# Cross-attention and mixture feed-forward on eight cores: evacuations moved between ScalarE and VectorE, y split in halves, the last bases summed by transposes

## The chip, the cores and the metric

The kernel runs on eight cores of one Trainium2 chip, as one program on each. Every core has its own two batches of 128 rows and its own copy of all weights; the cores exchange nothing. The time of a run is that of the slowest core on the device, in microseconds (us); lower is better. On each core five engines work side by side and meet only through semaphores: TensorE (PE; its weight loads are PEld), VectorE (DVE), ScalarE (ACT), GpSimd (POOL) and SyncE (SP, which here only issues DMAs).

## The reference, cut to what matters

```python
x = x + xattn(layernorm(x), ctx, ctx, Wc, bc)
x = x + ffn(layernorm(x), ...)

# xattn: 16 heads in 4 groups, head width 16; keys and values are ctx itself
scores = einsum('bghsd,bgtd->bghst', qh, kh) * 16 ** -0.5
out = einsum('bghst,bgtd->bghsd', softmax(scores), vh) @ Wc.T + bc

# ffn, xt is [T, 256]
topk_p, topk_idx = top_k(softmax(xt @ w_router), 4)        # of 128 experts
basis = silu(xt @ w_gate) * (xt @ w_up)                    # [T, 8, 128]
mix = p / sum(p),  p = amplitudes[..., 0]**2 + amplitudes[..., 1]**2
out = sum over the chosen experts of weight * scale * (mix[expert] @ basis) @ w_down
out = out + (silu(xt @ shared_gate) * (xt @ shared_up)) @ shared_down
```

Per core B = 2 batches, 128 rows and 128 context positions each, model width 256. All is float32.

## The kernel before, in words

`build` writes one instruction list for each engine by hand. Below its helpers, each engine's block is a flat list of calls, and that list is the order in which the engine works; an instruction that waits holds up all that stand behind it on its engine. There is no loop over tiles and no planner. Nearly every step exists for batch 0 and batch 1 (first argument n) and often for two halves (h, p or c).

*Exact products from rounded parts.* Float32 operands are split into a rounded part "hi" and the remainder "lo", and a product is three matmuls: hi·hi, hi·lo and lo·hi. So `q_hi`, `q_lo` and `q_again` (the rounded queries a second time) fill `q_parts`, `k_hi` and `k_lo` fill `k_parts`, `weight_hi(i)` and `weight_lo(i)` split five pieces of the feed-forward weights (0 and 2: gate halves, 1 and 3: up halves, 4: shared), and `y_hi` and `y_lo` split y. These splits are ordinary work of ScalarE, VectorE and GpSimd.

*Attention.* Batch n's rows are normalised (`stats_of` to `q_lo`), queries and keys are transposed on TensorE (`transpose_q`, `transpose_k`) and copied out of PSUM (`evacuate_qT`, `evacuate_kT`). `max_scores` makes all scores once only for their maxima (`maxima` on VectorE, four per batch). The maxima go into a spare column of `q_parts`, which is transposed again (`transpose_q_max`, `evacuate_q_max`), so that `scores` comes out with its maximum subtracted; `exps` on ScalarE makes the probabilities. `values` multiplies them with the context and a column of ones, `evacuate_values` copies that out, `transpose_values` turns it, and `reciprocal` and `divide` normalise it. `transpose_attn`, `evacuate_attnT` and `project` bring it through the projection into y, whose PSUM bank `seed_y` has filled with x plus bias (`add_bias`). A mean of the projection's rows (`mean_projection`, `evacuate_wbar`, `center_projection`, `transpose_projection`) is taken off it beforehand, so that y is already centred. `mean_projection` needs only the weights; 18 matmuls on constants (`keep_warm`) come first of all.

*Feed-forward.* `y_full` copies y out on ScalarE, `y_hi` and `y_lo` split it, and `wide` (L819) makes the three products for one half c of the contraction and one bank of 512 columns: `gate`, `up`, `shared_in`, each called for c = 0 and c = 1, for batch 1's second up half in quarters of 256 columns. They use five PSUM banks in turn (`ORDER`, `bank_read`), so a product waits until the reader of the bank's last content is done. `transpose_x1`, `stats2_of` to `rsqrt2` give the second normalisation; `route`, `copy_logits`, `best_logits`, `mark_four`, `choose`, `transpose_chosen`, `mix_experts` and `weigh` give each row's coefficients for the eight bases. `basis(n, k)` (L1168, VectorE) makes the weighted bases, which are summed: batch 0 on GpSimd (`sum_to_four`, `sum_to_two`, `sum_to_one`), batch 1 partly there and partly on TensorE: `sum_first_half` and `sum_to_one` add bases 0 to 3, `add_45` adds 4 and 5, `add_most` adds both sums, and TensorE transposes that and bases 6 and 7 by matmuls with the identity that add up in one bank. `down_shared` and `down_mixed` give the result, `output(n)` adds x1, and SP stores it.

Lines: L657 warming matmuls, L664 mean projection, L681 and L693 transposes of keys and queries, L706 maximum scores, L720 transposes with the maxima, L735 scores, L754 values, L762 and L768 transposes of values and attention, L785 projection, L801 router, L819 feed-forward products, L879 and L883 the last sums, L900 the mixed down product; ScalarE L453 mean projection, L489 and L494 query copies, L516 value copies, L520 attention copy, L540 weight rounding; VectorE L1035 first query copy, L1040 weight difference, L1055 maxima, L1060 reciprocals, L1075 attention times projection mean, L1088 y's low part; GpSimd L363 weight rounding, L368 weight difference, L385 and L390 `add_45` and `add_most`.

## Time and profile before

| | |
|---|---|
| median of 3 runs (range) | 49.81 us (49.28 to 50.7) |
| the profiled execution | 49.28 us |
| its span on the slowest core, core 4 (all cores) | 47.5 us (46.4 to 47.5) |
| TensorE busy | 42.2 us, 89% of the span, 273 instructions |
| VectorE busy | 34.2 us, 72%, 131 instructions |
| ScalarE busy | 27.7 us, 58%, 66 instructions |
| GpSimd busy | 27.7 us, 58%, 35 instructions |
| the chain that ended last: TensorE, DMA, VectorE, GpSimd | 77%, 8%, 3%, 3% of the span |

The shares are means over stages of different kind. TensorE's busy time counts a matmul to its modelled end, and matmuls overlap, so a full TensorE may still wait a little between two of them; the chain of waits puts such short waits under TensorE as well. The trace is of one execution on core 4, unless a row names another core.

### The profile page before, as it was taken

The page shows a single profiled execution, that of the slowest core. Times are in us where ns is not written, and L with a number is a line of the kernel's source. Part 1 is how long each engine was busy: PE and PEld are TensorE (multiplying, and loading weights), DVE is VectorE, ACT ScalarE, POOL GpSimd, SP SyncE. Part 2 cuts the span into 40 slices and gives each one's busy share as a digit, 9 for nine tenths or more (in the row PEclk, how much of TensorE's full clock was granted, in tenths as well). Part 3 has the DMA queues.
Part 4 walks back from the last instruction along what each step waited for, and adds up shares of the span by engine and source line. Part 5 has one row for each costly group of instructions (what it writes and reads, how often), then busy time and mean ns, then how long its engine had stood idle before and what let it go on. Part 6 is the DMA issues. An engine that isn't in the chain of part 4 may idle for free.

```text
span 47.5 us, 961 instructions; the slowest of 8 cores (46.4 to 47.5 us)
## 1 busy us (share of the span) xinstructions
PE 42.2 (89%) x273; PEld 33.6 (71%) x273; DVE 34.2 (72%) x131; ACT 27.7 (58%) x66; POOL 27.7 (58%) x35
## 2 busy tenths in 40 slices
PE   3999099999899999999999999999999999969700
PEld 2764099969459959775778888588887889939400
DVE  2975479996995896832996099999999798952110
ACT  3900781829999998899965799720554605701000
POOL 3205240535929999999249969805916985885000
PEclk9999999999999999999999999999999999999999
DMA  0393636999889983000000000000000000001102
GB/s 0 108 98 129 122 126 254 407 400 319 153 287 313 266 179 113 11 0 7 0 0 0 0 0 0 0 0 14 0 0 0 0 0 0 0 0 61 49 27 84
DMA packets 3876, 4.19 MB, mean 88 GB/s; under 512 B 800, under 2 KB 2848, under 8 KB 3872
## 3 DMA queue, kind: packets, MB, share of 16 engines
q1 hardware_dynamic: 3872, 4.14, 31.5%
q8 instruction: 2, 0.03, 0.3%
q14 instruction: 2, 0.02, 0.1%
HBM read 3.88 MB, written 0.26 MB: 87 GB/s over the span
## 4 chain that ended last, share of the span: by engine, by line
PE 77%; DMA 8%; DVE 3%; POOL 3%; issue 2%; SPq 1%; ACT 1%; POOLq 0%
PE bank L819 30%; DMA ctx_sb<-in_ctx 8%; PE bank L735 6%; PE bank L706 5%; PE bank L754 5%; PE bank L785 4%; PE bank L693 4%; PE bank L720 3%; PE bank L681 3%; PE bank L664 3%; PE bank L801 2%; PE bank L762 2%; PE bank L895 2%; DVE q_parts L1055 1%; PE bank L778 1%
## 5 line engine op out<-in xcount | busy, mean ns | idle before, releaser
L368 POOL TENSOR_TENSOR w_lo<-w_all,w_hi 128x1024 fp32r<-128x1024 f32 x4 | 10.0, 2510 | 1.3 <-ACT w_hi L540 1.3
L819 PE MATMUL bank<-w_hi,yT_hi 128*128 128x512 f32 (+1 forms) x22 | 9.2, 416 | 0.0
L819 PE MATMUL bank<-w_lo,yT_hi 128*128 128x512 f32 (+1 forms) x22 | 8.2, 374 | 0.0
L819 PE MATMUL bank<-w_hi,yT_lo 128*128 128x512 f32 (+1 forms) x22 | 8.2, 374 | 0.0
L1055 DVE TENSOR_REDUCE q_parts<-bank 128x4 fp32r<-128x512 f32 x8 | 5.5, 691 | 1.1 <-PE bank L706 0.9
L1168 DVE SCALAR_TENSOR_TENSOR bases<-bank,coeff,gated 128x128 f32<-128x128 f32 x16 | 4.7, 343 | 0.1
L819 PEld LDWEIGHTS bank<-w_hi,yT_hi 128*128 128x128 f32 x22 | 4.1, 188 | 0.8 <-issue 0.2
L819 PEld LDWEIGHTS bank<-w_hi,yT_lo 128*128 128x128 f32 x22 | 4.1, 188 | 0.8
L657 PE MATMUL bank<-const-bfloat16-1.0 128*128 128x256 bf16 x18 | 4.0, 414 | 0.8 <-PEq L1355 0.8
L819 PEld LDWEIGHTS bank<-w_lo,yT_hi 128*128 128x128 f32 x22 | 4.2, 190 | 0.4
L505 ACT ACTIVATE probs<-bank 128x512 f32<-128x512 f32 x7 | 4.0, 607 | 0.1
L706 PE MATMUL bank<-kT,qT 128*128 128x256 f32 x16 | 3.9, 341 | 0.1
L363 POOL TENSOR_TENSOR w_hi<-w_all,const-float32-1.0 128x1024 fp32r<-128x1024 f32 x2 | 3.9, 1984 | 0.0
L570 ACT ACTIVATE tanh_g<-bank,rstd 128x512 f32<-128x512 f32 x4 | 2.7, 682 | 1.9 <-PE bank L819 1.9
L657 PEld LDWEIGHTS bank<-const-bfloat16-1.0 128*128 128x128 bf16 x18 | 2.5, 142 | 1.8 <-issue 0.7
L333 POOL TENSOR_TENSOR rstd<-var_eps,neg_half 128x1 f32<-128x1 f32 x2 | 1.2, 598 | 4.3 <-DVE var_eps L1005 4.3
L735 PE MATMUL bank<-q_maxT,kT 128*128 128x256 f32 x16 | 3.6, 319 | 0.0
L394 POOL TENSOR_TENSOR rstd<-var,neg_half 128x2 f32<-128x2 f32 x2 | 1.4, 698 | 3.5 <-DVE var L1104 3.5
L540 ACT ACTIVATE w_hi<-w_all 128x1024 fp32r<-128x1024 f32 x3 | 3.2, 1075 | 0.0
L706 PEld LDWEIGHTS bank<-kT,qT 128*128 128x128 f32 x16 | 2.7, 222 | 0.3 <-issue 0.3
L735 PEld LDWEIGHTS bank<-q_maxT,kT 128*128 128x128 f32 x16 | 2.4, 189 | 0.7 <-ACT q_maxT L494 0.6
L1154 DVE SCALAR_TENSOR_TENSOR gated<-tanh_g,bank 128x512 f32<-128x512 f32 x4 | 2.7, 678 | 0.2 <-ACT tanh_g L570 0.2
(140 smaller groups left out, 104.4 us busy)
## 6 DMA issues: line engine op xcount, KB each, us to landing
w_all<-in_L_ffn_w_gate SPq DMA_DIRECT2D x2, 512.0 KB, 7.8
w_all<-in_L_ffn_w_up SPq DMA_DIRECT2D x2, 512.0 KB, 9.1
rows<-in_x SPq DMA_DIRECT2D x2, 128.0 KB, 3.8
wc_sb<-in_L_xattn_Wc SPq DMA_DIRECT2D x1, 256.0 KB, 5.2
w_all<-in_L_ffn_shared_w_gate SPq DMA_DIRECT2D x1, 256.0 KB, 9.2
w_all<-in_L_ffn_shared_w_up SPq DMA_DIRECT2D x1, 256.0 KB, 10.7
down_sb<-in_L_ffn_shared_w_down SPq DMA_DIRECT2D x1, 256.0 KB, 9.1
out<-out_sb SPq DMA_DIRECT2D x2, 128.0 KB, 1.7
```

Of the source, the lines that this page charges most:

```text
L363: nc.gpsimd.tensor_tensor(piece(w_hi, i), piece(w_all, i), nc.const_aps.tensor(1.0, [P, KC, W], F32), ALU.mult).then_inc(w_hi_done[i], 1)
L368: nc.gpsimd.tensor_tensor(piece(w_lo, i), piece(w_all, i), f32(piece(w_hi, i)), ALU.subtract).then_inc(w_lo_done[i], 1)
L505: nc.scalar.activation(probs[n][v][:, :, :].rearrange("t x s -> t (x s)"), ps_score[v % 2][:, :], ACT.Exp, scale=SCORE_SCALE).then_inc(pro ...
L540: nc.scalar.activation(piece(w_hi, i), piece(w_all, i), ACT.Copy).then_inc(w_hi_done[i], 1)
L570: nc.scalar.activation(tanh_g[half][n][:, :], ffn_bank(n, "gate", half)[:, :], ACT.Tanh, scale=rstd2[n][:, 1:2]).then_inc(tanh_done[n], 1)
L657: nc.tensor.matmul(dst[:, 0:W // 2], ones[:, 0:P], ones[:, 0:W // 2], start=True, stop=True)
L706: t = nc.tensor.matmul(ps_max[p][:, 2 * T * j:2 * T * (j + 1)], qT[n][:, h, 2 * p + j, :], kT[:, n, p, :, :].rearrange("r a t -> r (a t)") ...
L735: t = nc.tensor.matmul(ps_score[p][:, 2 * S * a:2 * S * (a + 1)], kT[:, n, p, a, :], q_maxT[n][:, h, 2 * p:2 * p + 2, :].rearrange("r j s ...
L819: t = nc.tensor.matmul(ffn_bank(n, what, half)[:, 0:width], l[n][:, c, :], r[:, c, col:col + width], start=(c == 0 and i == 0), stop=(c == ...
L1055: nc.vector.tensor_reduce(places[:, p, :, :, 3 * DH], ps_max[p][:, :].rearrange("s (j a t) -> s j a t", a=2, t=T), AX.X, ALU.max).then_inc ...
L1154: nc.vector.scalar_tensor_tensor(out=gated[half][n][:, :], in0=tanh_g[half][n][:, :], scalar=1.0, in1=ffn_bank(n, "gate", half)[:, :], op0 ...
L1168: nc.vector.scalar_tensor_tensor(out=bases[n][:, k, :], in0=src, scalar=coeff[n][:, k:k + 1], in1=gated[half][n][:, i * I:(i + 1) * I], op ...
```

## The change

It moves work between engines, splits some steps and reorders all four lists.

- **ScalarE to VectorE**: batch 1's second query copy, both value copies of batch 0, batch 1's second maximum copy, batch 0's second attention copy, and half of batch 0's y rounding.
- **VectorE to ScalarE**: both roundings of batch 1's queries; ScalarE also makes one of the two second copies of them (`q_again_second`) in place of GpSimd.
- **Weights**: rounding of piece 0 goes from ScalarE to GpSimd, of pieces 1 and 2 from GpSimd to ScalarE; the difference of piece 2 from GpSimd to VectorE.
- **y by halves**: `y_hi(n, c)` and `y_lo(n, c)` for each half c of the contraction with a semaphore each, and every `wide` product waits for its own half only. `gate(0, 1, 0)` is the first product.
- **Last bases**: `add_45` and `add_most` go; TensorE adds up the sum of bases 0 to 3 and bases 4, 5, 6 and 7 by five transposes (`is_transpose=True`). `output(0)` stands behind the last basis.
- **TensorE**: 22 instead of 18 warming matmuls, and two pairs of `bridge` matmuls on constants between the first transposes and scores.
- The top four are kept by setting the other four places of `max`'s result instead of by copying; several semaphores are merged or split; the two stores are waited for together.

The core of the diff:

```diff
@@ gpsimd, its list
             rsqrt(0)
             k_lo(0)
             k_lo(1)
+            rsqrt(1)
+            copy_values(0)
+            q_again(1)
+            center_projection()
+            weight_hi(0)
+            weight_lo(0)
             copy_values(1)
-            rsqrt(1)
-            q_again(0)
-            q_again(1)
-            copy_values(0)
-            center_projection()
-            weight_lo(0)
-            weight_hi(1)
-            weight_hi(2)
-            weight_lo(2)
+            weight_lo(1)
             rsqrt2(0)
-            weight_lo(1)
             weight_lo(3)
             rsqrt2(1)
...
             sum_first_half(1)
             sum_to_one(1)
-            add_45()
-            add_most()
             split_shared_lo(1)
@@ scalar
+            def q_hi(n, h):
+                act.wait_ge(rstd_done, n + 1)
+                act.wait_ge(centered, n + 1)
+                nc.scalar.activation(q_place(n, h, 0), half_of(xc[n], h), ACT.Copy,
+                                     scale=rstd[n][:, 0:1]).then_inc(q_hi_done[n], 1)
...
-                nc.scalar.activation(yT_hi[n][:, :, :].rearrange("p c s -> p (c s)"),
-                                     yT[n][:, :, :].rearrange("p c s -> p (c s)"), ACT.Copy).then_inc(y_hi_done, 1)
+            def y_hi(n, c):
+                act.wait_ge(y_done[n], 1)
+                nc.scalar.activation(yT_hi[n][:, c, :], yT[n][:, c, :], ACT.Copy).then_inc(y_hi_done[c], 1)
...
             round_constants()
+            normalize_first()
             k_hi(0)
-            normalize_first()
...
             evacuate_kT(0)
+            evacuate_kT(1)
             evacuate_qT(0, 1)
-            evacuate_kT(1)
+            q_hi(1, 0)
+            q_hi(1, 1)
+            q_again_second(0)
             evacuate_wbar()
...
             exps(0, 1)
-            weight_hi(0)
             evacuate_q_max(0, 1)
-            evacuate_values(0, 0)
-            evacuate_qT(1, 1)
             evacuate_wcT()
             exps(0, 2)
             exps(0, 3)
             evacuate_q_max(1, 0)
+            weight_hi(1)
+            exps(1, 0)
+            exps(1, 1)
             evacuate_attnT(0, 0)
-            evacuate_values(0, 1)
-            exps(1, 0)
-            evacuate_q_max(1, 1)
-            exps(1, 1)
-            evacuate_attnT(0, 1)
+            weight_hi(2)
             exps(1, 2)
             exps(1, 3)
             y_full(0)
-            y_hi(0)
             evacuate_values(1, 0)
+            y_hi(0, 1)
             evacuate_values(1, 1)
+            weight_hi(3)
+            weight_hi(4)
...
@@ tensor
+            def bridge(count):
+                for _ in range(count):
+                    nc.tensor.matmul(ps_w[:, D:2 * D], ones[:, 0:P], ones[:, 0:W // 2], start=True, stop=True)
...
-            def add_most():
-                pe.wait_ge(most_done, 1)
+            def add_first():
+                pe.wait_ge(z_done[1], 1)
                 pe.wait_ge(zT_done, 1)
-                nc.tensor.matmul(ps_z[1][:, 0:S], most[:, :], ident_f[:, :], start=True, stop=False)
+                nc.tensor.matmul(ps_z[1][:, 0:S], zsum[1][:, :], ident_f[:, :], start=True, stop=False, is_transpose=True)
...
-            keep_warm(18, bank[3])
+            keep_warm(22, bank[3])
             pe.wait_ge(const_made, 1)
+            transpose_q(0, 0)
             transpose_k(0)
-            transpose_q(0, 0)
+            transpose_q(0, 1)
+            bridge(2)
             transpose_k(1)
-            transpose_q(0, 1)
             max_scores(0, 0)
             max_scores(0, 1)
+            bridge(2)
             mean_projection()
...
+            gate(0, 1, 0)
             transpose_values(1, 1)
             gate(0, 0, 0)
-            gate(0, 1, 0)
             transpose_attn(1, 0)
             gate(0, 0, 1)
+            transpose_attn(1, 1)
+            gate(0, 1, 1)
             project(1, 0)
+            project(1, 1)
             route(0)
...
             down_shared(0)
             down_mixed(0)
-            add_most()
+            add_first()
+            add_basis(4)
+            add_basis(5)
             add_basis(6)
             add_basis(7)
             down_shared(1)
@@ vector
             maxima(0, 0)
-            q_hi(1, 0)
             maxima(0, 1)
             q_lo(1, 0)
-            bias_statistics()
-            q_hi(1, 1)
+            q_lo(1, 1)
             maxima(0, 2)
             maxima(0, 3)
-            mean_of_bias()
-            q_lo(1, 1)
-            add_bias(0)
+            evacuate_qT(1, 1)
             maxima(1, 0)
             maxima(1, 1)
-            reciprocal(0, 0)
-            divide(0, 0)
+            bias_statistics()
+            evacuate_values(0, 0)
+            mean_of_bias()
             maxima(1, 2)
             maxima(1, 3)
-            add_bias(1)
+            add_bias(0)
+            reciprocal(0, 0)
+            evacuate_values(0, 1)
+            divide(0, 0)
+            evacuate_q_max(1, 1)
             reciprocal(0, 1)
             divide(0, 1)
-            weigh_attn(0)
-            y_lo(0)
-            mean_of_residual(0)
+            evacuate_attnT(0, 1)
+            add_bias(1)
+            weight_lo(2)
+            y_hi(0, 0)
+            y_lo(0, 0)
+            stats2_of(0)
             reciprocal(1, 0)
-            stats2_of(0)
+            y_lo(0, 1)
+            moments2_of(0)
             divide(1, 0)
             reciprocal(1, 1)
-            moments2_of(0)
+            weigh_attn(0)
+            divide(1, 1)
+            mean_of_residual(0)
             square_amplitudes()
+            weigh_attn(1)
...
             basis(1, 6)
+            basis(1, 7)
             output(0)
-            basis(1, 7)
             output(1)
```

## Rows read from the trace of the kernel before

**Rows 1.** The head of the page: span of the slowest core, range over the cores.
```profile
span 47.5 us, 961 instructions; the slowest of 8 cores (46.4 to 47.5 us)
```
**Rows 2.** Stretches of core 4: start:end, length, busy us (instructions) per engine, TensorE clock, DMA.
```profile
10.32:23.27 12.95, 12.62 (x114) 9.80 (x113) 9.37 (x23) 12.13 (x29) 10.65 (x8) 1.00 0.61 162
23.27:41.23 17.96, 17.91 (x99) 14.90 (x100) 15.65 (x66) 10.41 (x27) 12.10 (x11) 1.00 0.00 1
41.23:44.91 3.68, 3.25 (x22) 2.45 (x21) 1.29 (x6) 0.46 (x2) 1.77 (x4) 1.00 0.10 36
```
**Rows 3.** Chain of waits (start, us, what) and one timeline row: the tail, one transpose.
```profile
20.04 0.11 PE bank L768
...
41.65 0.47 POOL sum L385
...
42.25 0.46 POOL most L390
...
42.76 0.49 PE L879 MATMUL bank<-ident_f,most 128*128 128x128 f32 x2 [0.39 <-POOL most L390]
...
43.24 0.45 PE bank L883 x4
```
**Rows 4.** TensorE's timeline (start, us, what, idle before): core 4, then core 3.
```profile
0.78 4.00 PE L657 MATMUL bank<-const-bfloat16-1.0 128*128 128x256 bf16 x18 [0.78 <-PEq L1355]
...
7.96 1.18 PE L706 MATMUL bank<-kT,qT 128*128 128x256 f32 x4
...
10.32 0.54 PE L720 MATMUL bank<-ident_r,q_parts 128*128 128x128 f32 x4
...
6.83 0.70 PE L706 MATMUL bank<-kT,qT 128*128 128x256 f32 x4
...
9.18 0.53 PE L720 MATMUL bank<-ident_r,q_parts 128*128 128x128 f32 x4 [0.79 <-DVE q_parts L1055]
```
**Rows 5.** Chain of waits, core 4: a maximum, two pairs of scores, the router.
```profile
12.39 0.70 DVE q_parts L1055
...
15.46 0.24 PE bank L735 x2
...
19.56 0.47 PE bank L735 x2
...
26.16 0.45 PE bank L801 x4
```
**Rows 6.** ScalarE's groups, 10.4 to 21.72: busy us, mean ns | idle before, releaser.
```profile
L489 ACT ACTIVATE qT<-bank 128x512 fp32r<-128x512 f32 x2 | 1.2, 602 | 0.0
L540 ACT ACTIVATE w_hi<-w_all 128x1024 fp32r<-128x1024 f32 x1 | 1.1, 1106 | 0.0
L516 ACT ACTIVATE valuesT<-bank 128x256 f32<-128x256 f32 x2 | 0.8, 416 | 0.2 <-PE bank L754 0.2
...
L453 ACT ACTIVATE wbar<-bank 128x256 f32<-128x256 f32 x1 | 0.4, 383 | 1.1 <-PE bank L664 1.1
```
**Rows 7.** VectorE's groups, 8.7 to 23.2, in the same form.
```profile
L1055 DVE TENSOR_REDUCE q_parts<-bank 128x4 fp32r<-128x512 f32 x8 | 5.5, 691 | 1.1 <-PE bank L706 0.9
...
L1060 DVE RECIPROCAL den_rec<-bank 128x8 f32<-128x8 f32 x2 | 0.4, 207 | 0.7 <-PE bank L762 0.7
```
**Rows 8.** Timeline of VectorE and GpSimd, core 4.
```profile
7.12 0.76 DVE L1035 CAST qT<-bank 128x256 fp32r<-128x256 f32 x2 [0.26 <-PE bank L693]
...
16.44 3.93 POOL L363 TENSOR_TENSOR w_hi<-w_all,const-float32-1.0 128x1024 fp32r<-128x1024 f32 x2
...
19.72 0.93 DVE L1075 SCALAR_TENSOR_TENSOR attn_w<-attn,wbar 128x256 f32<-128x256 f32 x1
20.45 2.43 POOL L368 TENSOR_TENSOR w_lo<-w_all,w_hi 128x1024 fp32r<-128x1024 f32 x1
...
22.27 0.90 DVE L1088 TENSOR_TENSOR yT_lo<-yT,yT_hi 128x256 fp32r<-128x256 f32 x1 [1.61 <-ACT yT_hi L524]
...
24.48 1.24 DVE L1040 TENSOR_TENSOR w_lo<-w_all,w_hi 128x1024 fp32r<-128x1024 f32 x1
```

More of the change, by code:

```diff
@@ L150, in build @@
         logits = two("logits", [P, E + TOPK])
-        top8 = two("top8", [P, 8])
         best4 = two("best4", [P, 8])
@@ L168, in build @@
         zsum = two("zsum", [P, I])
-        sum45, most = sb("sum45", [P, I]), sb("most", [P, I])
         tanh_s = two("tanh_s", [P, SI])
@@ L317, in _ @@
                 sp.wait_ge(out_done, n + 1)
-                sp.dma_start(out[n], out_sb[n][:, :]).then_inc(out_stored[n], 16)
-            for n in range(B):
-                sp.wait_ge(out_stored[n], 16)
+                sp.dma_start(out[n], out_sb[n][:, :]).then_inc(out_stored, 16)
+            sp.wait_ge(out_stored, 16 * B)
         @block.gpsimd
         def _(pool):
-            nc.gpsimd.memset(ident_f[:, :], 0.0).then_inc(zeroed, 1)
-            nc.gpsimd.memset(neg_half[:, :], -0.5).then_inc(zeroed, 1)
-            pool.wait_ge(zeroed, 2)
+            nc.gpsimd.memset(ident_f[:, :], 0.0).then_inc(ident_step, 1)
+            nc.gpsimd.memset(neg_half[:, :], -0.5).then_inc(ident_step, 1)
+            pool.wait_ge(ident_step, 2)
             nc.gpsimd.affine_select(out=ident_f[:, :], in_=ident_f[:, :], compare_op=ALU.not_equal, fill=1.0,
-                                    base=0, pattern=[[-1, P]], channel_multiplier=1).then_inc(ident_made, 1)
+                                    base=0, pattern=[[-1, P]], channel_multiplier=1).then_inc(ident_step, 1)
             def rsqrt(n):
@@ L377, in split_shared_lo @@
             def split_shared_lo(n):
+                pool.wait_ge(sT_hi_done, n + 1)
                 pool.wait_ge(sT_done, n + 1)
-                pool.wait_ge(sT_hi_done, n + 1)
                 nc.gpsimd.tensor_tensor(sT_lo[n][:, :, :], sT[n][:, :, :], f32(sT_hi[n][:, :, :]),
                                         ALU.subtract).then_inc(sT_lo_done, 1)
-            def add_45():
-                pool.wait_ge(bases_done[1], 6)
-                nc.gpsimd.tensor_tensor(sum45[:, :], bases[1][:, 4, :], bases[1][:, 5, :], ALU.add).then_inc(sum45_done, 1)
-            def add_most():
-                pool.wait_ge(z_done, 2)
-                pool.wait_ge(sum45_done, 1)
-                nc.gpsimd.tensor_tensor(most[:, :], zsum[1][:, :], sum45[:, :], ALU.add).then_inc(most_done, 1)
             def rsqrt2(n):
@@ L620, in _ @@
             y_full(0)
-            y_hi(0)
             evacuate_values(1, 0)
+            y_hi(0, 1)
             evacuate_values(1, 1)
-            split_down_hi()
-            weight_hi(4)
-            residual(0)
-            evacuate_attnT(1, 0)
-            tanh(0, 0)
-            evacuate_attnT(1, 1)
-            copy_logits(0)
-            weight_hi(3)
-            y_full(1)
-            exp_logits(0)
-            tanh(0, 1)
-            y_hi(1)
-            residual(1)
-            tanh_shared(0)
-            copy_chosenT(0)
-            copy_logits(1)
-            evacuate_sT(0)
-            exp_logits(1)
+            weight_hi(3)
+            weight_hi(4)
+            evacuate_attnT(1, 0)
+            evacuate_attnT(1, 1)
+            residual(0)
+            y_full(1)
+            copy_logits(0)
+            tanh(0, 0)
+            residual(1)
+            exp_logits(0)
+            tanh_shared(0)
+            y_hi(1, 1)
+            tanh(0, 1)
+            copy_logits(1)
+            y_hi(1, 0)
+            copy_chosenT(0)
+            exp_logits(1)
+            evacuate_sT(0)
+            split_down_hi()
+            tanh(1, 0)
+            copy_chosenT(1)
+            tanh_shared(1)
             split_shared_hi(0)
-            tanh_shared(1)
-            copy_chosenT(1)
-            tanh(1, 0)
             tanh(1, 1)
@@ L935, in _ @@
             scores(1, 1)
+            seed_y(0)
             transpose_values(0, 1)
-            project(0, 0)
+            transpose_attn(0, 0)
             scores(1, 2)
@@ L1284, in _ @@
             weight_lo(4)
+            add_powers()
             best_logits(0)
-            add_powers()
             add_bases_powers()
             keep_four(0)
-            weigh_attn(1)
+            mean_of_residual(1)
+            half_reciprocal(0)
+            stats2_of(1)
             negate_top(0)
+            gate(0, 0)
+            moments2_of(1)
             mark_four(0)
+            variance2(1)
+            choose(0)
             guard_powers()
-            gate(0, 0)
-            mean_of_residual(1)
@@ L1307, in _ @@
+            y_lo(1, 0)
+            negate_top(1)
+            y_lo(1, 1)
+            mark_four(1)
+            gate(0, 1)
+            choose(1)
             weigh(0)
-            gate(0, 1)
             basis(0, 0)
@@ L1325, in _ @@
             shared_basis(1)
+            guard_sum(1)
             invert_sum(1)
+            gate(1, 0)
             weigh(1)
-            gate(1, 0)
             basis(1, 0)
```

241 lines of the change are left out of this document (121 added, 120 removed).

## The prediction

> **What bounds the kernel now.** I read the spans first: the slowest core needs 47.5 us of the profiled 49.28, so 1.8 us lie outside the span [rows 1]; the median of the three runs, 49.81, is 0.53 above this execution. Then the slowest core, cut into stages [rows 2]. From 23.27 to 41.23 (the feed-forward part) TensorE is busy 17.91 of 17.96 us: there only less TensorE work or an earlier start shortens anything. From 10.32 to 23.27 (the attention) TensorE shows 12.62 of 12.95, but ScalarE 12.13 and VectorE 9.37: two engines full, one with room. From 41.23 on comes a tail with holes. The chain of waits and the order of TensorE's work say where these can give:
>
> - The tail [rows 3]: GpSimd adds bases 4 and 5 (0.47 us, from 41.65) and then the sum of bases 0 to 3 to them (0.46), and TensorE idles 0.39 us for that before it transposes the result (0.49) and two more bases (0.45).
> - The beginning [rows 4]: on core 4 the 18 warming matmuls take 4.00 us, 0.22 each, the engine's lower level (1.2 GHz), and four score matmuls at 7.96 still take 1.18 us; on core 3 the same four take 0.70, the upper level (2.4 GHz). Yet core 3 then idles 0.79 us for VectorE's maxima.
> - The attention [rows 5]: the chain passes through a maximum on VectorE at 12.39 (0.70 us in which TensorE waits), and score pairs (eight in all) that cost 0.24 us when nothing is missing cost 0.47 when their ScalarE copy is late. That pair and three others (0.44, 0.44, 0.31) hide 0.7 us of waiting inside "PE", so with the maximum TensorE could give up about 1.4 us.
> - ScalarE [rows 6] idles 1.1 us for the averaged projection and then hardly again. VectorE [rows 7] idles 1.1 us before maxima and 0.7 before reciprocals, and 1.61 us before y's low part [rows 8].
>
> **The change part by part.**
>
> *Tail.* Both GpSimd additions leave. Five single-pass transposes at 0.11 us (the one at 20.04 in [rows 3]) replace 0.49 + 0.45 us of two-pass matmuls: 0.94 − 0.55 = 0.39 us. The idle 0.39 goes as well, since the first of the five needs only the sum of bases 0 to 3, an input that the second GpSimd addition already had. Late next is the last basis, which now stands ahead of the first output on VectorE instead of behind it. Bounds: −0.78, and 0 if VectorE reaches its last basis that much later. I take −0.7. The first output, now behind the last basis, leaves later but before the second, which ends the run.
>
> *Beginning.* The normalising of batch 0 moves ahead of the copy that waits for the context's transfer; two roundings of batch 1 leave VectorE's place between the first maxima; four more warming matmuls and two pairs of bridging ones (eight at 0.22 or, at the upper level, about 0.11) fill holes. On core 3, VectorE's path is what the first transposed maximum waits for, so it gains about one rounding there: at most the 0.38 us of a VectorE copy of 256 columns [rows 8]; as it has 128 I take 0.25. On core 4 the level matters too: 1.18 − 0.70 = 0.48 us on the four matmuls alone [rows 4]. Bounds: +1.8 (all eight added matmuls at 0.22 in the way, no rise) and −0.75 (0.25 + 0.48, rounded up). I take −0.4, nearer to the rows that show a gain, since the added matmuls stand where TensorE waits.
>
> *Attention, ScalarE.* Leaving before y is copied out: one query copy and one maximum copy (0.60 each), two value copies (0.42 each), one weight rounding (1.11) and one transposed attention copy (at most a value copy, 0.42): 3.45 us with that one at 0.3. Arriving: two weight roundings, 2.2 us. Net −1.25. Three 128-column copies of batch 1's queries also arrive, at most 0.42 each, but ahead of the averaged projection, in the idle 1.1 us [rows 6]; 0.15 at most sticks out.
>
> *Attention, VectorE.* Arriving: two value copies at 0.38, two of 512 columns at twice that, an attention copy and half of y's rounding at 0.38 at most, and one weight difference at 1.24 [rows 8]: 4.3 us. Moved behind the first gate matmul: attn's weighting (0.93) and half of y's low part (0.45). That is 2.9 us into 3.4 us of idle [rows 7, 8]: it fits with 0.5 us over. So TensorE could give 1.4, ScalarE 1.25, VectorE 0.5; the smallest counts, together with what the earlier beginning already shifts. I take −0.6 for this stage; bounds −1.25 and +2.4 (first rival).
>
> One rule speaks against moving these copies. By the rows, 512 columns cost VectorE 0.76 us (two of 0.38) against ScalarE's 0.60. The Trainium skill (Advanced Engine Details and Errata, TRN2 Errata) has ScalarE closer to PSUM and VectorE closer to SBUF, and would leave all five where they are; by the overheads in its Perfetto Trace Analysis (Optimizing Scalar/DVE Operations), about 125 against 51 ns, the five would add an estimated 0.37 us of engine time. The trace agrees in sign. What decides is that VectorE has idle time there and ScalarE none.
>
> *GpSimd.* One of two weight roundings and one difference leave; it then does a rounding, a difference, a small copy and another difference in a row. The copy of batch 1's values now stands behind 4.4 us of weights; its reader is values of batch 1, the last of the attention, so it is free.
>
> *Feed-forward.* TensorE's work is the same. The router of batch 0 moves from 2.9 us after the stage's start (26.16 [rows 5]) to behind four gate pieces at about 0.7, four transposes at 0.11 and two projections at 0.44: 4.1 us. VectorE has 17.96 − 15.65 = 2.31 us of room there [rows 2]; it waits 1.2 us longer for the logits and takes attn's weighting (0.4 without its stall), so 0.7 us stays. I take 0; if that cover goes, the last bases come late. The semaphores, the single wait on the stores and the marks written by a memset count as nothing: none is waited for on the chain; at most ±0.1.
>
> *Sum.* −0.7 − 0.4 − 0.6 = −1.7: 49.28 becomes 47.6 in this execution, **48.1 us** against the median.
>
> **Rivals.**
>
> *A. VectorE locked out by GpSimd (slower).* In [rows 8] attn's weighting starts at 19.72 and ends at 20.65, 0.28 us after GpSimd's roundings end at 20.37; y's low part ends at 23.17, 0.29 us after GpSimd's difference ends at 22.88. A VectorE instruction with two SBUF inputs thus waits for the whole GpSimd one. In the new order the bias addition of batch 0 (two SBUF inputs), with reciprocal, division and the new copies behind it, meets `weight_lo(1)`, which GpSimd starts when ScalarE is through `weight_hi(1)`. Counted from the maximum that releases `transpose_q_max(1, 0)`, VectorE has bias statistics (256 columns, like a copy), a value copy and two maxima ahead (0.38 + 0.38 + 2 × 0.69): 2.1 us; ScalarE has the transpose's copy and the rounding, 0.54 on TensorE (10.32 [rows 4]) and then 0.6 + 1.1: 2.2, or later if it is behind. So the margin is about 0.1 us. If GpSimd wins, VectorE loses 2.43 us: −1.7 + 2.4 gives 50.5. Against it: ScalarE has two exponentials ahead of that copy, about as long as other 512-column copies, 0.6 each, and the less it keeps up the later GpSimd starts. The Trainium skill (SBUF — State Buffer, SBUF: two separate sides) calls this pair of ports an exclusive lock held for the whole instruction; by that rule the price is the whole 2.4, and the trace agrees.
>
> *B. VectorE becomes the bound.* If the 0.7 us in the feed-forward stage or the 0.5 in the attention isn't usable because waits fall in other places, the 0.6 of the attention and about half of the tail go: 49.81 − 0.4 − 0.35 = 49.1. For it: 4.3 us arrive on an engine whose order is fixed by hand. Against it: the idle time of [rows 7, 8] is larger.
>
> *C. The clock does not follow.* TensorE stays at its lower level until 10 us on core 4, and four bridges at 0.22 stand against two roundings at 0.25 that leave VectorE: −0.4 becomes +0.4, 48.9. For it: core 4 was kept busy for 4 us and stayed low [rows 4].
>
> **Chances.** Forecast 0.57 (its own range 47.0 to 48.8), C 0.13, B 0.17, A 0.13. The range for 8 in 10 is 47.0 (−0.75, −1.25 and −0.78 together) to 50.0, leaving out most of A. A median of this kernel moves by about 2% (1.0 us) without a change. Faster than 48.81: nearly all of the forecast, some of C and B, 0.64. Slower than 50.81: A with no gain at the beginning (50.9), 0.09. Within: 0.27.
>
> **What would show it.** Right: the first gate matmul on core 4 near 22.3 instead of 23.27; four score matmuls at 0.70 on all cores; no idle before the transposes in the tail and 2.9 instead of 3.68 us from the last up matmul to the last output. Wrong: a bias addition of 2 us or more (A); idle on TensorE before up or basis transposes with VectorE as releaser (B); 1.18 us again for the four matmuls (C).

## The result, and the profile after

The changed kernel takes 47.53 us (median of 12 runs, 47.03 to 49.36) against 50.25 for the kernel before on the same chip (median of 12). Ratios and the numbers of single kernels below leave out runs in which a die was held back or that lie over 1.5% above the fastest of their kernel; three kernels (whole meeting, old kernel with the new tail, bias on GpSimd) have only one run left for that reason and no ratio. So taken the ratio is 0.958, 95% interval 0.953 to 0.963: 4.2% faster, about 2.1 us, where −1.7 us (3.4%) were forecast. The profiled execution took 48.04 us, the third longest of the twelve. Its page begins so (busy us, share of the span, instructions):

```profile
span 45.9 us, 977 instructions; the slowest of 8 cores (44.5 to 45.9 us)
...
PE 40.3 (88%) x280; PEld 32.4 (70%) x280; DVE 36.3 (79%) x136; ACT 28.0 (61%) x66; POOL 22.5 (49%) x30
```

VectorE has 2.1 us more of work than the table of before gives it, GpSimd 5.2 less. The same three stages as in [rows 2], on core 4:

```profile
10.17:21.97 11.80, 11.64 (x109) 8.92 (x109) 10.64 (x26) 10.70 (x25) 8.82 (x7) 1.00 0.87 234
21.97:39.91 17.94, 17.94 (x104) 15.03 (x103) 15.36 (x68) 11.33 (x30) 9.83 (x9) 1.00 0.01 3
39.91:42.77 2.86, 2.83 (x22) 2.33 (x20) 1.55 (x5) 0.55 (x2) 1.15 (x2) 1.00 0.12 41
```

The attention got 1.15 us shorter on this core, and of the engines it is VectorE that took the work (10.64 of 11.80 instead of 9.37 of 12.95) while ScalarE now has a little room (10.70 instead of 12.13). The feed-forward stage is as long as before (17.94), the tail 0.82 shorter. But look over the cores. The first gate matmul was at 22.14 to 23.27 on the eight cores before; now it lies between 20.95 (core 1) and 22.55 (core 0), and the spans differ accordingly:

```profile
core 0: 45.9 us, clock 1.000
core 1: 44.5 us, clock 1.000
core 2: 45.2 us, clock 1.000
...
core 4: 45.3 us, clock 1.000
...
core 7: 45.6 us, clock 1.000
```

Two things make a core late in this execution. On cores 0, 2 and 7 it is the lock of the first rival, in another place than foretold. GpSimd's list in time on core 0 (start, duration, line; in brackets idle before and what ended it):

```profile
12.91 1.89 POOL L359 TENSOR_TENSOR w_hi<-w_all,const-float32-1.0 128x1024 fp32r<-128x1024 f32 x1 [1.39 <-DMA w_all<-in_L_ffn_w_gate]
14.88 2.38 POOL L364 TENSOR_TENSOR w_lo<-w_all,w_hi 128x1024 fp32r<-128x1024 f32 x1
17.21 0.43 POOL L339 COPY v_ones<-ctx_sb 128x64 f32<-128x64 f32 x1
```

VectorE in time, first on core 0, then (last line) on core 1:

```profile
15.51 2.04 DVE L1073 SCALAR_TENSOR_TENSOR xcb<-bias_bc,bias_mean,xc 128x256 f32<-128x256 f32 x1
17.47 0.19 DVE L1086 RECIPROCAL den_rec<-bank 128x8 f32<-128x8 f32 x1
...
15.30 0.62 DVE L1073 SCALAR_TENSOR_TENSOR xcb<-bias_bc,bias_mean,xc 128x256 f32<-128x256 f32 x1
```

GpSimd waits 1.39 us for the gate weights, so its first weight difference still runs (14.88 to 17.26) when the bias addition comes; that ends 0.28 us after it. On core 1 the weights were there at 11.28 and the same meeting costs 0.14 (0.62 against 0.48 alone). By core the addition took 2.04, 0.62, 1.33, 0.62, 0.63, 0.63, 0.64 and 1.66 us. On core 4 it is the rows of batch 1, for which VectorE waits with the maxima behind it:

```profile
7.82 0.43 DVE L1023 BATCH_NORM_STATS2 stats<-rows 128x6 f32<-128x256 f32 x1 [0.82 <-DMA rows<-in_x]
...
8.83 1.28 DVE L1081 TENSOR_REDUCE q_parts<-bank 128x4 fp32r<-128x512 f32 x2
```

The beginning holds a loss as well. ScalarE on core 3, before and (below the dots) after:

```profile
3.78 0.31 ACT L466 ACTIVATE k_parts<-ctx_sb 128x128 fp32r<-128x128 f32 x1 [1.44 <-DMA ctx_sb<-in_ctx]
4.71 0.68 ACT L472 ACTIVATE q_parts<-xc,rstd 128x128 fp32r<-128x128 f32 x2
...
4.92 0.31 ACT L462 ACTIVATE k_parts<-ctx_sb 128x128 fp32r<-128x128 f32 x1
5.14 0.68 ACT L468 ACTIVATE q_parts<-xc,rstd 128x128 fp32r<-128x128 f32 x2
```

On cores 3, 5, 6 and 7 the context had landed early, and its copy (3.14 to 3.78) stood in time in which ScalarE waited anyway. Now it always stands behind the normalising and ahead of the queries' second copies, which start at 5.03 to 5.32 instead of 4.71 to 4.86; with the queries' transposes now first on TensorE, the first score matmul comes at 7.20 to 7.59 on these cores instead of 6.82 to 6.97. Where the context landed late the new order helps: on cores 2 and 4 those copies start at 4.91 and 5.16 instead of 5.43 and 5.51. No run undoes this order alone.

The tail answers to [rows 3]; TensorE on core 4:

```profile
40.46 0.59 PE L900 MATMUL bank<-down_sb,zT 128*128 128x256 f32 x2
40.89 0.27 PE L878 MATMUL bank<-ident_f,zsum 128*128 128x128 f32 x1
41.00 0.60 PE L882 MATMUL bank<-ident_f,bases 128*128 128x128 f32 x4
41.35 0.36 PE L895 MATMUL bank<-down_hi,sT_hi 128*128 128x256 f32 x1
```

Five transposes take 0.46 us from start to start, with no idle. From the last up matmul's start to the last matmul's start it is 2.73 us on every core, 3.55 before.

### The profile page after: what moved, and what is told of

It reads as the page before. It is cut to its first block, busy times and chain, and to the rows that moved or that the text cites. A ratio compares the mean times of both kernels' runs of the same rounds, so it can differ in the third digit from the quotient of the medians.

```text
span 45.9 us, 977 instructions; the slowest of 8 cores (44.5 to 45.9 us)
## 1 busy us (share of the span) xinstructions
PE 40.3 (88%) x280; PEld 32.4 (70%) x280; DVE 36.3 (79%) x136; ACT 28.0 (61%) x66; POOL 22.5 (49%) x30
## 4 chain that ended last, share of the span: by engine, by line
PE 73%; DVE 10%; DMA 5%; issue 3%; ACT 1%; POOL 1%; ACTq 0%
PE bank L818 31%; DMA rows<-in_x 5%; PE bank L705 5%; DVE xcb L1073 4%; PE bank L734 4%; PE bank L784 4%; PE bank L753 4%; PE bank L692 4%; PE bank L895 3%; PE bank L719 2%; PE bank L800 2%; PE bank L900 2%; PE bank L663 2%; PE bank L680 1%; DVE q_maxT L1008 1%
## 5 line engine op out<-in xcount | busy, mean ns | idle before, releaser
L364 POOL TENSOR_TENSOR w_lo<-w_all,w_hi 128x1024 fp32r<-128x1024 f32 x3 | 7.1, 2379 | 0.1
L381 POOL TENSOR_TENSOR rstd<-var,neg_half 128x2 f32<-128x2 f32 x2 | 2.3, 1156 | 6.2 <-DVE var L1128 6.2
L535 ACT ACTIVATE w_hi<-w_all 128x1024 fp32r<-128x1024 f32 x4 | 4.1, 1058 | 0.0
L692 PE MATMUL bank<-ident_r,q_parts 128*128 128x128 f32 x16 | 2.0, 248 | 1.1 <-ACT q_parts L468 1.1
L370 POOL TENSOR_TENSOR down_lo<-down_sb,down_hi 128x512 fp32r<-128x512 f32 x1 | 1.3, 1295 | 2.8 <-ACT down_hi L539 2.8
```

The lines of the kernel that those rows point to most:

```text
L364: nc.gpsimd.tensor_tensor(piece(w_lo, i), piece(w_all, i), f32(piece(w_hi, i)), ALU.subtract).then_inc(w_lo_done[i], 1)
L535: nc.scalar.activation(piece(w_hi, i), piece(w_all, i), ACT.Copy).then_inc(w_hi_done[i], 1)
L692: t = nc.tensor.transpose(ps_q[h][:, (2 * p + j) * S:(2 * p + j + 1) * S].bitcast(F32R), q_block(n, h, p, j), ident_r[:, :])
```

## The experiments

This table has, for the runs of each kernel, the mean span of the eight cores, the slowest core's span, and the time that lies outside it (time less slowest span), in us. The kernel before ran beside each.

| kernel | mean span | slowest | outside | median time |
|---|---|---|---|---|
| before | 46.9 | 47.4 | 1.78 | 49.2 |
| changed | 44.82 | 45.31 | 2.12 | 47.5 |
| whole meeting | 45.96 | 46.30 | 2.07 | 48.4 |
| meeting in pieces | 45.74 | 46.05 | 2.49 | 48.55 |
| pieces | 44.89 | 45.33 | 2.50 | 47.83 |
| start undone | 44.83 | 45.38 | 2.12 | 47.46 |
| tail undone | 45.61 | 46.10 | 2.12 | 48.21 |
| copies back | 45.66 | 45.95 | 1.78 | 47.73 |
| y whole | 45.42 | 45.95 | 2.11 | 48.1 |
| rows first | 44.45 | 44.75 | 2.10 | 46.79 |
| old kernel, new tail | 46.75 | 47.3 | 1.75 | 49.05 |
| lean | 44.46 | 44.68 | 1.80 | 46.46 |
| lean, no bridges | 44.51 | 44.80 | 1.82 | 46.62 |
| bias on GpSimd | 45.0 | 45.3 | 1.76 | 47.06 |

**The meeting made certain.**

```diff
             weight_hi(0)
+            pool.wait_ge(max_done[1], 3)
             weight_lo(0)
```

> GpSimd's first weight difference is made to wait for the third maximum of batch 1, so that on every core VectorE's bias addition of batch 0 (two SBUF inputs) meets it a little after its start. Theory (the lock is what made cores 0, 2 and 7 late in the changed kernel): the addition takes about 1.7 us on all eight cores (2.38 of the difference, less the 0.6 of the fourth maximum, plus 0.28 behind it, less what had passed) where five cores showed 0.62 to 0.64; first gate matmul 0.8 to 1.3 us later on those five cores, about the same on core 0; median 47.9 to 48.7. Rival (late gate weights, not the lock, made those cores late): no core moves by more than 0.3, median 47.3 to 47.7.

The addition took 1.98 to 1.99 us on all eight cores, and the first gate matmul came at 22.44 to 22.91 on seven of them (at 23.70 on core 3, whose granted clock was 0.957): the lateness of core 0 everywhere, +1.14 us of mean span in the one run of the table. The rival falls; the weights were early here (11.1 to 11.9) and only the meeting was changed.

**The same in four pieces.**

```diff
-                nc.gpsimd.tensor_tensor(piece(w_lo, i), piece(w_all, i), ...)
+                for j in range(4):
+                    nc.gpsimd.tensor_tensor(part(w_lo, i, j), part(w_all, i, j), ...)   # w_hi too
```

> The same meeting, but GpSimd's weight roundings and differences are cut into four instructions of 256 columns. Theory (VectorE is locked out for one whole GpSimd instruction, not for the stretch of work): the addition takes at most 0.48 + 0.6 + 0.28 = 1.4 us and 0.9 on average, first gate matmul 0.5 to 1.0 us earlier than with whole instructions. Rival (VectorE stays out as long as GpSimd has work of this kind queued): 1.7 us or more again and no gain over the whole instructions.

Half of it came. The addition fell to 1.02 to 1.04 us on seven cores (0.86 on one), but the first gate matmul moved by about 0.1 only (22.02 to 22.66). VectorE on core 4 shows where the time went back:

```profile
15.61 1.04 DVE L1081 SCALAR_TENSOR_TENSOR xcb<-bias_bc,bias_mean,xc 128x256 f32<-128x256 f32 x1
...
18.92 0.84 DVE L1081 SCALAR_TENSOR_TENSOR xcb<-bias_bc,bias_mean,xc 128x256 f32<-128x256 f32 x1
19.69 1.75 DVE L1074 TENSOR_TENSOR w_lo<-w_all,w_hi 128x1024 fp32r<-128x1024 f32 x1
21.36 0.75 DVE L1008 CAST yT_hi<-yT 128x128 fp32r<-128x128 f32 x1
```

and GpSimd beside it:

```profile
14.94 2.99 POOL L370 TENSOR_TENSOR w_lo<-w_all,w_hi 128x256 fp32r<-128x256 f32 x4 [1.02 <-DVE q_parts L1089]
...
18.06 3.97 POOL L370 TENSOR_TENSOR w_lo<-w_all,w_hi 128x256 fp32r<-128x256 f32 x4
```

Four pieces take 2.99 us instead of 2.38, so the second difference ends at 22.0 and meets VectorE's own weight difference (1.75 instead of 1.22) and y's rounding (0.75 instead of 0.22). That GpSimd's second set takes 3.97 us, where it takes 2.98 on six cores of the next run, shows that it was kept out too. The Trainium skill (SBUF — State Buffer, SBUF: two separate sides) says that whichever of the two starts first keeps the ports for its whole instruction; the trace agrees: 1.98 or 1.02 us for the addition by the length of the piece it meets, and 3.97 instead of 2.98 us the other way round.

```diff
-            pool.wait_ge(max_done[1], 3)      # pieces kept
```

> The changed kernel with GpSimd's weight roundings and differences in four pieces each and nothing else. Theory: the longest bias addition falls from 2.04 to under 1.4 us, the spread of the first gate matmul over the cores (20.95 to 22.55) shrinks to about 1 us, and the time falls by 0.3 to 0.7 to a median of 46.8 to 47.2. Rival (the cut costs GpSimd more than it frees, its fixed cost per instruction being the larger): the weights come late, TensorE waits before the first gate matmuls for GpSimd, 47.6 to 48.5.

Without the forced meeting the pieces did what was expected of single cores (first gate 21.16 to 22.18, longest addition 1.03), but the spans are those of the changed kernel, and 0.4 us more lie outside them. No gain.

**The beginning.**

```diff
-            keep_warm(22, bank[3])
+            keep_warm(18, bank[3])
-            bridge(2)          # both
```

> The changed kernel with 18 warming matmuls and without the four bridging ones. Theory (they lift the granted clock): on about three cores the first four score matmuls start at 0.77 each instead of 0.43 and the first transposed maximum is 0.3 to 0.5 us later there; since the slowest core sets the time, 47.6 to 48.1. Rival (the earlier work alone lifts it): all cores at 0.43 still, the first transposes 0.3 us earlier, 47.2 to 47.5.

TensorE on core 4 and (last line) core 3:

```profile
7.48 1.20 PE L705 MATMUL bank<-kT,qT 128*128 128x256 f32 x4
8.47 1.91 PE L663 MATMUL bank<-wc_sb,average 128*128 128x256 f32 x4
...
7.33 0.72 PE L705 MATMUL bank<-kT,qT 128*128 128x256 f32 x4
```

On cores 4 and 5 the four score matmuls take 1.20 and 1.18 us again instead of 0.72; on core 4 the granted clock is 0.50 from 7.48 to 10.50, the lower of its two levels. In the changed kernel all eight show 0.42 to 0.43 between the first and the last of the four starts, 0.77 where the level is low. Over all fourteen kept traces, 8 of 24 cores need 0.99 to 1.20 us there with 18 warming matmuls, and none of 88 over 0.72 with 22. So the added matmuls do hold the level on cores that would lose it. But the time is the same, 47.46 against 47.53. On the six other cores the bridges put the mean projection 0.24 us later after the first score matmul, but not the first transposed maximum: it follows the first score matmul after 1.91 to 1.95 us on five of them here, and after 1.90 to 1.98 on six cores of the changed kernel. Without the bridges TensorE's weight load waits 0.24 us for VectorE's maxima there (core 0). As an edit by itself this part is worth nothing measurable.

**The tail.**

```diff
-                pe.wait_ge(z_done[1], 1)
-                nc.tensor.matmul(ps_z[1][:, 0:S], zsum[1][:, :], ident_f[:, :], ..., is_transpose=True)
+                pe.wait_ge(z_done[1], 3)      # add_45, add_most on GpSimd again
+                nc.tensor.matmul(ps_z[1][:, 0:S], most[:, :], ident_f[:, :], ...)
```

> The changed kernel with the old tail: GpSimd adds bases 4 and 5 and then the sum of bases 0 to 3 to them, and three two-pass matmuls take the place of five transposes. Theory: from the last up matmul to the last matmul's start 3.5 us on every core instead of 2.73, and the time is 0.7 to 0.85 higher, 48.2 to 48.4. Rival (the tail's gain comes from the first output's place behind the last basis on VectorE, which this kernel keeps): 2.7 to 2.9 still, 47.5 to 47.7.

3.72 to 3.74 us from last up to last matmul on each core, 1.0 more than with the transposes (theory 0.8), and +0.79 in the spans; 48.21 us. The rival falls: the first output's new place without the transposes gives nothing. TensorE on core 4 waits again:

```profile
40.90 0.49 PE L889 MATMUL bank<-ident_f,most 128*128 128x128 f32 x2 [0.60 <-POOL most L386]
41.22 0.61 PE L893 MATMUL bank<-ident_f,bases 128*128 128x128 f32 x4
```

```diff
-            add_45()
-            add_most()
...
-                nc.tensor.matmul(ps_z[1][:, 0:S], most[:, :], ident_f[:, :], start=True, stop=False)
+                nc.tensor.matmul(ps_z[1][:, 0:S], zsum[1][:, :], ident_f[:, :], ..., is_transpose=True)
...
+            add_basis(4)
+            add_basis(5)
             add_basis(6)
```

> The kernel before with the new tail alone (no GpSimd additions, five transposes), but with the first output still ahead of the last basis on VectorE, as before. Theory: that basis then starts at 42.75 on core 4 as before and is transposed no earlier than 43.15, where the old third matmul pair stood at 43.30, so only 0.2 to 0.4 of the 0.83 appear: from the last up matmul to the last matmul's start 3.2 to 3.3 us instead of 3.55, median 0.2 to 0.4 under that of the kernel before. Rival (the GpSimd sum was all that held the tail): 2.7 to 2.8 us and 0.7 to 0.85 under.

3.30 us in the old kernel, −0.25. The transposes alone bring a third; for the rest both are needed, the transposes and the first output behind the last basis. In this run VectorE on core 0 still has the output first (41.30) and the last basis at 41.65.

```profile
41.30 0.42 DVE L1189 TENSOR_TENSOR out_sb<-bank,x 128x256 f32<-128x256 f32 x1 [0.57 <-PE bank L899]
41.65 0.34 DVE L1169 SCALAR_TENSOR_TENSOR bases<-bank,coeff,gated 128x128 f32<-128x128 f32 x1
```

**The copies.**

```diff
 # ScalarE's list, and out of VectorE's
+            evacuate_qT(1, 1)
+            evacuate_values(0, 0)
...
+            evacuate_values(0, 1)
...
+            evacuate_q_max(1, 1)
...
+            evacuate_attnT(0, 1)
```

> The changed kernel with five evacuations back on ScalarE (the second query copy and the second maximum copy of batch 1, both value copies and the second attention copy of batch 0), all orders and the places of the weight roundings otherwise kept. ScalarE then has 2 x 0.60 + 2 x 0.42 + 0.3 = 2.3 us more in the attention. Theory (moving the copies is what the attention's gain comes from): first gate matmul 0.8 to 1.6 us later than in the changed kernel on every core, median 48.2 to 49.0. Rival (the new order of TensorE's work gave it, and either engine could do the copies): within 0.3 us, and the bias addition, with VectorE emptier, meets GpSimd's rounding earlier and is stalled longer.

First gate at 22.19 to 22.58, +0.84 us of mean span: the theory's size. Core 4, 9.20 to 22.24 (TensorE, weight loads, VectorE, ScalarE, GpSimd):

```profile
9.20:22.24 13.04, 11.93 (x110) 8.99 (x109) 10.42 (x21) 12.25 (x30) 8.81 (x7) 1.00 0.63 208
```

Its waits of TensorE name ScalarE:

```profile
PE bank L739 <- ACT q_maxT L490: 0.8, 1, 0.8
...
PE bank L789 <- ACT attnT L516: 0.3, 1, 0.3
```

The median rose by 0.2 us only, below the theory's 48.2, since 0.34 us less lies outside the span; more on that below. The second bias addition, earlier by 1.8 us on core 4, took 2.15 us on six cores without harm: the weight difference behind it started at 19.53 on core 4, sooner than in the changed kernel (19.86).

**The halves of y.**

```diff
-                pe.wait_ge(y_lo_done[c], n + 1)
+                for k in range(KC):
+                    pe.wait_ge(y_lo_done[k], n + 1)
```

> The changed kernel, but every product of the feed-forward part waits for both halves of y's low part, as before the change; copies and orders are kept. Theory: the halves let 4 gate pieces run ahead; the first gate matmul now waits for the second low part (22.5 instead of 21.2 on core 4), and as the first piece of three matmuls (0.66 us) and the transposes around it no longer fill that wait, 0.6 to 1.2 us are lost: 48.1 to 48.7. Rival (the second half is there about as early, the wait is short): 0.3 at most, 47.6 to 47.8.

48.1 us, +0.60 of mean span. TensorE on core 1, with nothing of its own between the transposes and the first product:

```profile
20.75 0.38 PE L761 MATMUL bank<-ident_f,valuesT 128*128 128x128 f32 x2
21.75 0.47 PE L818 MATMUL bank<-w_hi,yT_hi 128*128 128x512 f32 x1 [0.62 <-issue]
```

**The late transfer.**

```diff
+            sp.dma_start(rows[:, 1, :], x[1]).then_inc(x_loaded[1], 16)
             sp.dma_start(wc_sb[:, :, :], ...).then_inc(wc_loaded, 16)
-            sp.dma_start(rows[:, 1, :], x[1]).then_inc(x_loaded[1], 16)
```

> The changed kernel with the transfer of batch 1's rows issued ahead of that of the projection. In the trace of the changed kernel VectorE waits for these rows on the core where they land last, 0.8 us after its copy of the first queries, and the maxima of batch 0 stand behind them in its order. Theory (late rows are one of the two things that make single cores late): statistics of batch 1 start 0.4 to 1.0 us earlier on every core, no core has its third pair of maximum scores over 1.6 us after the first (1.46 on most now, 2.33 on core 4), and the median falls by 0.2 to 0.5, to 47.0 to 47.3. Rival (the projection's mean and what follows it are then as late): TensorE waits before the mean's matmuls for the projection's transfer, 47.5 to 48.0.

46.79 us, a ratio of 0.954 to the kernel before (0.948 to 0.960). The statistics of batch 1 start at 6.6 on core 4 (7.8 in the changed kernel), no core's third pair of maximum scores is more than 1.47 us behind the first, and all cores have their first gate matmul between 20.73 and 21.18. Issue to landing of the rows on core 4 (least, median, most of the two transfers), in the changed kernel:

```profile
DMA to landing us min/median/max: 2.3/4.0/5.6
```

and with the rows first (over the eight cores the most falls from 4.2 to 5.6 us to 3.3 to 4.2):

```profile
DMA to landing us min/median/max: 2.0/2.6/3.3
```

TensorE shows no wait for the projection's transfer, so the rival falls. The gate weights were also there by 11.5 on all cores of this run, so the locks of cores 0, 2 and 7 didn't show. The other traces point the same way: with the old order the first bias addition took over 1.0 us on 11 of 40 cores (the changed kernel, start undone, tail undone, copies back, y whole), with the new order on none of 24 (this kernel and the two lean ones below, 0.95 at most). Why the weights land sooner isn't shown.

**What lies outside the span.** To the order of the transfers comes this, in GpSimd's list behind the identity:

```diff
-            nc.vector.memset(average[:, :], 1.0 / D)
+            nc.gpsimd.memset(average[:, :], 1.0 / D)
...
-                nc.vector.memset(var_scale[:, i:i + 1], scale)          # three times, var_shift too
+                nc.gpsimd.memset(var_scale[:, i:i + 1], scale)
```

> The changed kernel with the rows of batch 1 loaded ahead of the projection and seven constants written by GpSimd instead of VectorE. In all runs so far the time outside the slowest span was one number for each kernel: 1.78 for the kernel before and the one with the copies back (131 VectorE instructions in the profile's count), 2.12 for the others (136), 2.5 where GpSimd had 42 instead of 30. Theory (it goes by the number of instructions that VectorE and GpSimd have to be given): with 129 on VectorE and 37 on GpSimd 1.78 lie outside again and the median is 46.4 to 46.5, the spans as in the run with the rows first (44.75 for the slowest on average). Rival (it goes by something else that the new order brought): 2.1 outside still, 46.7 to 46.9.

1.80 us outside (1.76 to 1.83), 46.46 us, ratio 0.945 (0.942 to 0.948): by the ratios 5.5% faster than the kernel before and 1.4% faster than the changed one, the intervals apart. So the time outside goes by the instruction lists. Counted with waits (core 0), VectorE's has 172 entries here and in every kernel with 1.75 to 1.82 us outside, 179 in the others; GpSimd's 58 or 59 with the pieces, 46 to 54 elsewhere; TensorE's 342 or 372 made no difference. With two counts alone, a step and a slope can't be told apart, and what happens in that time no trace here shows.

```diff
-            bridge(2)          # both; keep_warm(22) stays
```

> The same without the four bridging matmuls, 22 warming ones kept. In the run with the rows first TensorE has no idle of over 0.2 us from its first transpose to the feed-forward part, so work taken off it counts in full. Theory (the warming matmuls alone hold the upper level): four first score matmuls at 0.43 between starts on all cores, first gate matmul 0.2 to 0.35 earlier, median 0.2 to 0.3 under the run with the bridges. Rival (the bridges hold it): 0.77 on some cores and the time the same or up to 0.4 higher.

All eight cores at 0.42 to 0.43, so 22 warming matmuls held the level here. But the time is not lower (46.62): the first gate matmul comes 13.7 to 14.1 us after the first score matmul, with the bridges 13.6 to 14.1. TensorE, 0.24 us ahead after the scores, has lost that already at the first transposed maximum, 1.92 to 1.93 us after the first score matmul here and 1.88 to 1.93 with the bridges. Its weight load there names VectorE's maxima (core 0):

```profile
9.36 0.39 PEld L723 LDWEIGHTS bank<-ident_r,q_parts 128*128 128x128 f32 x4 [0.24 <-DVE q_parts L1083]
```

So VectorE paces the kernel up to there. That left the question whether it paces the attention too.

```diff
 # GpSimd
             center_projection()
+            add_bias(0)        # tensor_tensor(xcb, bias_bc, xc, add)
+            add_bias(1)
             weight_hi(0)
             weight_lo(0)
             copy_values(1)
-            weight_lo(1)
+            weight_lo(2)
 # ScalarE: weight_hi(1) and weight_hi(2) change places; VectorE: weight_lo(1) behind divide(1, 1),
 # and three of the seven constants
```

> The kernel with the rows first and the constants on GpSimd, and with both bias additions moved to GpSimd, ahead of its first weight rounding (the bias's mean is then taken off where ScalarE copies y); VectorE and GpSimd also change two weight differences, so that VectorE's, now behind its last division, meets no GpSimd work. VectorE loses 1.3 us between the last maximum and y (two additions of 0.62 and 0.72) and the 0.43 us that its weight difference kept y waiting. Theory (VectorE paces the attention: without the bridges TensorE was 0.26 ahead and nothing came of it): first gate matmul 0.4 to 1.0 us earlier than 20.8 to 21.25, no VectorE instruction with two inputs in SBUF over 0.3 us above its bare time, median 45.7 to 46.2. Rival (TensorE, without idle between 10 and 21 us, paces it): within 0.2 us of 46.46, or later by up to 0.6 if the late weight difference keeps the first up matmuls waiting.

On core 4 it does not. Attention and feed-forward stage there, in this kernel:

```profile
9.00:20.70 11.70, 11.68 (x109) 8.90 (x109) 8.69 (x24) 10.76 (x25) 9.96 (x9) 1.00 0.86 238
20.70:39.02 18.32, 17.84 (x102) 14.74 (x100) 16.25 (x69) 11.24 (x29) 9.60 (x9) 1.00 0.01 2
```

and in the lean one:

```profile
9.00:20.83 11.83, 11.65 (x110) 8.93 (x109) 10.64 (x26) 10.72 (x25) 8.84 (x7) 1.00 0.72 236
20.83:38.52 17.69, 17.69 (x101) 14.76 (x100) 15.15 (x68) 11.04 (x29) 9.61 (x9) 1.00 0.00 1
```

VectorE is 2 us emptier, and the stage ends 0.13 us earlier (on cores 2 to 5 and 7 the first gate matmul follows the first score matmul after 13.56 to 13.68 us, on all eight of the lean kernel after 13.62 to 14.05); the feed-forward stage then loses 0.63, as VectorE's late weight difference holds up the residual. And on core 0 a new wait of 2.1 us came: ScalarE now rounds the second gate half first, and waits for it with the exponentials behind it.

```profile
17.44 1.06 ACT L547 ACTIVATE w_hi<-w_all 128x1024 fp32r<-128x1024 f32 x1 [2.19 <-DMA w_all<-in_L_ffn_w_gate]
18.40 1.07 ACT L512 ACTIVATE probs<-bank 128x512 f32<-128x512 f32 x2
```

The edit moved weight pieces as well as the additions, so it bounds what an emptier VectorE gives in this arrangement only. The lean kernel stays the best one.

## Why the prediction was right, and where its steps were not

The direction came out, and the size (−2.1 us by the ratio, −1.7 forecast); but not all terms did, and errors cancelled, so part of it is luck. Of its signs, the first gate matmul on core 4 came at 21.97 (near 22.3 foretold), the four score matmuls at 0.71 on all cores, and the tail at 2.86 (2.9); one sign of rival A, an addition of 2 us, came too.

- *Tail*, −0.7 forecast: −0.82 measured from start to start, below the bound of −0.78. The idle of 0.39 in [rows 3] is counted from the modelled end of a matmul (0.38 us) whose successor could start after 0.22; the wait to be won was about 0.55. The matmuls in turn gave less than 0.39: from start to start they took 0.72 us before and 0.46 now. The two errors cancel. That the output's place matters was said; neither it (3.73 us with the old sums) nor the transposes (3.30 with the old place) gives the 2.73 alone.
- *Beginning*, −0.4: mis-sized. The first transposed maximum came at 9.18 to 10.32 before (mean 9.63) and comes at 9.14 to 10.17 (mean 9.48): −0.15. The level is held on all cores, as forecast, but 0.48 us on four matmuls [rows 4] is no gain where VectorE's maxima come after them, on core 4 late by the rows of batch 1. The step that failed is the normalising ahead of the context's copy, counted as a gain: from the first score matmul to the first transposed maximum core 3 gained 0.37 us (2.35 to 1.98), more than the 0.25 forecast, but its first score matmul came 0.76 later; on cores 5, 6 and 7, where the context had landed early too, it came 0.38 to 0.60 later. The added matmuls, for which the bound allowed +1.8, cost nothing measurable (47.46 without them).
- *Attention*, −0.6: too small. First transposed maximum to first gate matmul shrank by 0.93 us on the mean of the cores; the copies are worth 0.84 of span and the halves 0.60 when undone one at a time. The step that failed is "the smallest counts": VectorE's 0.5 us of room was taken as the limit, with 0.76 us for a copy of 512 columns, which took 0.67, and the halves had no price of their own. They let TensorE do gate pieces in a wait that was not in the sum.
- *The rule against the copies* (the Trainium skill, Advanced Engine Details and Errata, TRN2 Errata) would have left them on ScalarE. A copy of 512 columns is slower on VectorE (0.67 against 0.60), so the trace agrees with the rule, and the move is still worth 0.84 us.
- *Feed-forward*, 0: 17.66 us from the first gate to the last up matmul on core 4, 17.67 before: right.
- *Small things at nothing*: wrong by 0.34 us. The new list of VectorE is longer by seven entries, and the time outside the span went from 1.78 to 2.12. The sum of the parts undone (0.79 + 0.84 + 0.60, the start 0.01) is 2.2, the mean span fell by 2.1, and 0.34 was given back: −1.75 by the table, close to the forecast's −1.7 for this reason. The table's kernel before (49.2 us) ran beside the experiments, though; beside the changed kernel its six shortest of twelve runs took 49.28 to 49.81, hence −2.1 by the ratio. The spans of only one of these runs are on record, so where the difference lies is open.
- *Rival A*: real (2.04 us on core 0), but not with `weight_lo(1)`. Its margin of 0.1 us was reckoned from ScalarE; what decided was when the gate weights land, which the prediction did not look at, and the partner was `weight_lo(0)` on three of eight cores. *B*: no long wait for VectorE in tail or feed-forward. *C*: the level followed, by the 22 warming matmuls.

## What to carry to other kernels

Read what differs between the cores, not the slowest one alone: an engine's order that fits when transfers land on time can meet a lock or a wait on the one core where they don't, and that core is the time. Price every reorder against the landing of the transfers that stand in the same queues, issue first what the first engine waits for, and compare the time outside the spans too, since it can take back part of a gain.

## What was not expected of the hardware

- The time outside the span took three values, 1.78, 2.12 and 2.5 us, each held within 0.1 us by all runs of a kernel, and moving seven memsets from VectorE to GpSimd brought it from 2.10 to 1.80.
- Cutting a GpSimd difference into four raised it from 2.38 to 2.99 us, and shorter locks met more VectorE instructions: the addition gained 0.96 us and the three that followed lost 0.36, 0.53 and 0.53.
- Issuing one transfer of 128 KB ahead of one of 256 KB shortened its way from 5.6 to 3.3 us on core 4 and took 0.6 us off the slowest core.
- A copy that waits for a transfer can be free where it stands: on four cores where the context had landed early, the first score matmul came 0.38 to 0.76 us later once its copy stood behind the normalising.
